# Expert weights by partition in the order of use, and the last rows of down loaded once

## The diff under test

`gate_up` reaches the kernel laid out anew: for each expert and partition one run of 4 x 384 floats (6144 bytes), in place of four runs of 1536 bytes, with the columns in the order gate 0 to 127, up 0 to 127, gate 128 to 191, up 128 to 191. The rounding and the rests read it without a permutation. The last 64 rows of `down` are loaded once. `w2hl` holds their rounded part on partitions 0 to 63 and their rest on 64 to 127; `twice` holds the rounded last hidden values on both halves, `twice_l` their rest on 64 partitions. So rounded x (rounded, rest) is one matmul, and rest x rounded is one over 64 rows; rest x rest of these 64 rows is no longer added. Each of the two operations that split `down` becomes two, of 512 elements per partition.

```diff
+        w2hl = sb("w2hl", [P, 2, D], F32R)
-        rest = sb("rest", [P, 2, CAP], F32R)
+        twice = sb("twice", [P, 2, CAP], F32R)
+        twice_l = sb("twice_l", [H2, 2, CAP], F32R)
...
-                sp.dma_start(w1[:, e % RAW, :, :], gate_up[e].rearrange("(k p) f -> p k f", p=P))\
+                sp.dma_start(w1[:, e % RAW, :, :], gate_up[e].rearrange("p (k f) -> p k f", k=KD))\
...
-                wait(sp, w2l_ready, e - RAW + 1)
+                wait(sp, w2l_ready, 2 * (e - RAW + 1))
                 sp.dma_start(w2[:, e % RAW, 0, :], down[e, 0:P, :]).then_inc(w2_loaded[e % RAW], 16)
-                for part in range(2):
-                    sp.dma_start(w2[part * H2:(part + 1) * H2, e % RAW, 1, :], down[e, P:, :])\
-                        .then_inc(w2_loaded[e % RAW], 16)
+                sp.dma_start(w2[0:H2, e % RAW, 1, :], down[e, P:, :]).then_inc(w2_loaded[e % RAW], 16)
...
-                    terms = ((hh, w2h, 0), (hh, w2l, 0), (hl, w2h, 0), (rest, w2h, 1), (rest, w2l, 1))
+                    terms = ((hh[:, s, cols], w2h[:, s, :]), (hh[:, s, cols], w2l[:, s, :]), (hl[:, s, cols], w2h[:, s, :]),
+                             (twice[:, s, cols], w2hl[:, s, :]), (twice_l[:, s, cols], w2hl[0:H2, s, :]))
...
-                    act.activation(packed(w1h[:, e % 2, :, :], part), halves(w1[:, e % RAW, :, :], part), ACT.Copy)\
-                        .then_inc(w1h_ready, 1)
+                    cols = part_cols(part)
+                    act.activation(w1h[:, e % 2, :, cols], w1[:, e % RAW, :, cols], ACT.Copy).then_inc(w1h_ready, 1)
...
-                act.activation(w2h[:, e % 2, :, :], w2[:, e % RAW, :, :], ACT.Copy).then_inc(w2h_ready, 1)
+                act.activation(w2h[:, e % 2, :], w2[:, e % RAW, 0, :], ACT.Copy).then_inc(w2h_ready, 1)
+                act.activation(w2hl[0:H2, e % 2, :], w2[0:H2, e % RAW, 1, :], ACT.Copy).then_inc(w2h_ready, 1)
...
-                dve.tensor_tensor(w2l[:, e % 2, :, :], w2[:, e % RAW, :, :], w2h[:, e % 2, :, :].bitcast(F32), ALU.subtract)\
+                dve.wait_ge(w2h_ready, 2 * e + 1)
+                dve.tensor_tensor(w2l[:, e % 2, :], w2[:, e % RAW, 0, :], w2h[:, e % 2, :].bitcast(F32), ALU.subtract)\
                     .then_inc(w2l_ready, 1)
+                dve.wait_ge(w2h_ready, 2 * e + 2)
+                dve.tensor_tensor(w2hl[P - H2:, e % 2, :], w2[0:H2, e % RAW, 1, :], w2hl[0:H2, e % 2, :].bitcast(F32),
+                                  ALU.subtract).then_inc(w2l_ready, 1)
...
+    gate, up = np.split(get("L0_ffn_gate_up_proj").reshape(EXPERTS, KD, P, 2 * HID), 2, 3)
+    gate_up = np.concatenate([gate[..., :P], up[..., :P], gate[..., P:], up[..., P:]], 3)
...
-        "gate_up": get("L0_ffn_gate_up_proj"),
+        "gate_up": gate_up.transpose(0, 2, 1, 3).reshape(EXPERTS, P, KD * 2 * HID),
```

More of the change, by code:

```diff
@@ L1404, in experts @@
         w2 = sb("w2", [P, RAW, 2, D])
-        w2h = sb("w2h", [P, 2, 2, D], F32R)
-        w2l = sb("w2l", [P, 2, 2, D], F32R)
+        w2h = sb("w2h", [P, 2, D], F32R)
+        w2l = sb("w2l", [P, 2, D], F32R)
+        w2hl = sb("w2hl", [P, 2, D], F32R)
         sg = sb("sg", [P, 2, 2 * CAP])
         hid = sb("hid", [P, 2, 2 * CAP])
-        hh = sb("hh", [P, 2, 2 * CAP], F32R)
+        hh = sb("hh", [P, 2, CAP], F32R)
         hl = sb("hl", [P, 2, CAP], F32R)
-        rest = sb("rest", [P, 2, CAP], F32R)
+        twice = sb("twice", [P, 2, CAP], F32R)
+        twice_l = sb("twice_l", [H2, 2, CAP], F32R)
         ye = sb("ye", [P, YE, CJ, D])
@@ L1448, in has, with part_cols @@
             return 0 <= e < EXPERTS
[L1450 to L1456, removed]
+        def part_cols(part):
+            return slice(0, 2 * P) if part == 0 else slice(2 * P, W1)
         def until_added(eng, e):
@@ L1537, in second_product @@
                 pe.wait_ge(hh_ready, 3 * (e + 1))
-                pe.wait_ge(w2l_ready, e + 1)
+                pe.wait_ge(w2l_ready, 2 * (e + 1))
                 for j in range(CJ):
@@ L1541, in second_product @@
                     cols = slice(j * P, (j + 1) * P)
-                    terms = ((hh, w2h, 0), (hh, w2l, 0), (hl, w2h, 0), (rest, w2h, 1), (rest, w2l, 1))
-                    for n, (h, w, part) in enumerate(terms):
-                        ins = pe.matmul(out_ps[j][:, :], h[:, s, cols], w[:, s, part, :],
-                                        start=(n == 0), stop=(n == len(terms) - 1))
+                    terms = ((hh[:, s, cols], w2h[:, s, :]), (hh[:, s, cols], w2l[:, s, :]), (hl[:, s, cols], w2h[:, s, :]),
+                             (twice[:, s, cols], w2hl[:, s, :]), (twice_l[:, s, cols], w2hl[0:H2, s, :]))
+                    for n, (h, w) in enumerate(terms):
+                        ins = pe.matmul(out_ps[j][:, :], h, w, start=(n == 0), stop=(n == len(terms) - 1))
                     ins.then_inc(out_done, 1)
@@ L1579, in round_first @@
                 for part in range(2):
-                    act.activation(packed(w1h[:, e % 2, :, :], part), halves(w1[:, e % RAW, :, :], part), ACT.Copy)\
-                        .then_inc(w1h_ready, 1)
+                    cols = part_cols(part)
+                    act.activation(w1h[:, e % 2, :, cols], w1[:, e % RAW, :, cols], ACT.Copy).then_inc(w1h_ready, 1)
             def round_second(e):
-                act.wait_ge(w2_loaded[e % RAW], 48 * (e // RAW + 1))
+                act.wait_ge(w2_loaded[e % RAW], 32 * (e // RAW + 1))
                 wait(act, out_done, CJ * (e - 1))
-                act.activation(w2h[:, e % 2, :, :], w2[:, e % RAW, :, :], ACT.Copy).then_inc(w2h_ready, 1)
+                act.activation(w2h[:, e % 2, :], w2[:, e % RAW, 0, :], ACT.Copy).then_inc(w2h_ready, 1)
+                act.activation(w2hl[0:H2, e % 2, :], w2[0:H2, e % RAW, 1, :], ACT.Copy).then_inc(w2h_ready, 1)
             def gates(e):
@@ L1599, in round_hidden @@
                 act.wait_ge(hid_ready, 2 * e + 1)
-                act.activation(hh[:, s, 0:CAP], hid[:, s, 0:CAP], ACT.Copy).then_inc(hh_ready, 1)
+                act.activation(hh[:, s, :], hid[:, s, 0:CAP], ACT.Copy).then_inc(hh_ready, 1)
                 act.wait_ge(hid_ready, 2 * e + 2)
-                act.activation(hh[P - H2:, s, CAP:], hid[P - H2:, s, CAP:], ACT.Copy).then_inc(hh_ready, 1)
-                act.activation(rest[0:H2, s, :], hid[P - H2:, s, CAP:], ACT.Copy).then_inc(hh_ready, 1)
+                act.activation(twice[P - H2:, s, :], hid[P - H2:, s, CAP:], ACT.Copy).then_inc(hh_ready, 1)
+                act.activation(twice[0:H2, s, :], hid[P - H2:, s, CAP:], ACT.Copy).then_inc(hh_ready, 1)
             act.wait_ge(weights_ready, 1)
@@ L1630, in first_rests @@
                     dve.wait_ge(w1h_ready, 2 * e + part + 1)
-                    dve.tensor_tensor(packed(w1l[:, e % 2, :, :], part), halves(w1[:, e % RAW, :, :], part),
-                                      packed(w1h[:, e % 2, :, :], part).bitcast(F32), ALU.subtract).then_inc(w1l_ready, 1)
+                    cols = part_cols(part)
+                    dve.tensor_tensor(w1l[:, e % 2, :, cols], w1[:, e % RAW, :, cols], w1h[:, e % 2, :, cols].bitcast(F32),
+                                      ALU.subtract).then_inc(w1l_ready, 1)
             def second_rests(e):
-                dve.wait_ge(w2h_ready, e + 1)
-                dve.tensor_tensor(w2l[:, e % 2, :, :], w2[:, e % RAW, :, :], w2h[:, e % 2, :, :].bitcast(F32), ALU.subtract)\
+                dve.wait_ge(w2h_ready, 2 * e + 1)
+                dve.tensor_tensor(w2l[:, e % 2, :], w2[:, e % RAW, 0, :], w2h[:, e % 2, :].bitcast(F32), ALU.subtract)\
                     .then_inc(w2l_ready, 1)
+                dve.wait_ge(w2h_ready, 2 * e + 2)
+                dve.tensor_tensor(w2hl[P - H2:, e % 2, :], w2[0:H2, e % RAW, 1, :], w2hl[0:H2, e % 2, :].bitcast(F32),
+                                  ALU.subtract).then_inc(w2l_ready, 1)
             def gated(e):
@@ L1652, in hidden_rests @@
                 dve.wait_ge(hh_ready, 3 * e + 1)
-                dve.tensor_tensor(hl[:, s, :], hid[:, s, 0:CAP], hh[:, s, 0:CAP].bitcast(F32), ALU.subtract)\
+                dve.tensor_tensor(hl[:, s, :], hid[:, s, 0:CAP], hh[:, s, :].bitcast(F32), ALU.subtract)\
                     .then_inc(hl_ready, 1)
                 dve.wait_ge(hh_ready, 3 * e + 2)
-                dve.tensor_tensor(rest[P - H2:, s, :], hid[P - H2:, s, CAP:], hh[P - H2:, s, CAP:].bitcast(F32),
+                dve.tensor_tensor(twice_l[:, s, :], hid[P - H2:, s, CAP:], twice[P - H2:, s, :].bitcast(F32),
                                   ALU.subtract).then_inc(hl_ready, 1)
```

## What the kernel has to compute

```python
logits = x @ router_weight.T
topw, topi = top_k(softmax(logits), 8);  topw = topw / sum(topw)
xe = zeros(64, 256, 512).at[flat_e, pos].set(x_rep, mode='drop')   # 256 places for each expert
gu = einsum('ech,ehf->ecf', xe, gate_up_proj)                      # 64 x 512 x 384
g, u = split(gu, 2, axis=-1)
h = silu(g) * u                                                    # 192 wide
ye = einsum('eci,eih->ech', h, down_proj)                          # 64 x 192 x 512
y = sum over the token's 8 experts of ye * topw
```

## Where the time went without the edit

| | |
|---|---|
| time, median of 3 (lowest to highest) | 1477.35 us (1475.09 to 1482.3) |
| the profiled execution's own time | 1480.94 us |
| its span | 1479.1 us |
| TensorE busy, share of the span | 78% |
| VectorE | 74% |
| GpSimd | 71% |
| ScalarE | 56% |
| moved by the DMA engines | 238.85 MB |
| mean granted TensorE clock | 0.854 of full speed |

### Profiler output for the unedited kernel

How to read it: one execution, slowest core, us unless ns; L and a number is a source line. 1 busy time by engine, 2 the same in 40 slices (tenths; PEclk the granted TensorE clock), 3 DMA queues, 4 the chain that set the end, 5 groups by cost and what they waited for, 6 DMA issues and landing times. The chain is left out here.

```text
span 1479.1 us, 19248 instructions
## 1 busy us (share of the span) xinstructions
PE 1158.0 (78%) x6450; PEld 769.2 (52%) x6450; DVE 1101.6 (74%) x1485; ACT 833.7 (56%) x1392; POOL 1043.1 (71%) x804
## 2 busy tenths in 40 slices
PE   6489989869887699688764404999999999999940
PEld 2244334534344344344331304998888888888840
DVE  2579969799787998788955303987878787887746
ACT  5365666545665258563331103887778777777733
POOL 1688677877999879999886163676777667677642
PEclk9679988879877889779766556999999999999985
DMA  6518223412243312533110107999999999999968
GB/s 232 137 43 261 58 65 92 143 50 60 57 108 103 83 32 57 143 100 72 29 29 1 57 1 238 260 301 292 292 297 295 294 295 291 294 286 289 283 109 328
DMA packets 124513, 238.85 MB, mean 161 GB/s; under 512 B 19184, under 2 KB 52336, under 8 KB 123776
## 3 DMA queue, kind: packets, MB, share of 16 engines
q1 hardware_dynamic: 91648, 170.37, 39.7%
q0 software_dynamic: 32768, 67.26, 19.2%
HBM read 151.58 MB, written 52.43 MB: 138 GB/s over the span
## 5 line engine op out<-in xcount | busy, mean ns | idle before, releaser
L1132 DVE TENSOR_TENSOR_SCAN hst<-hst,dbu 128x512 f32<-128x512 f32 x256 | 299.3, 1215 | 116.3 <-POOL dbu L948 87.7
L948 POOL TENSOR_TENSOR dbu<-rep,bc 128x1024 f32<-128x1024 f32 x128 | 302.0, 2361 | 76.5 <-PE y_ps L355 36.3
L1497 POOL DMA_INDIRECT sum_rows<-ye,tokens x128 | 205.2, 1603 | 120.8 <-ACT ye L1567 90.1
L355 PE MATMUL y_ps<-dbu,cs 128*32 128x512 f32 x512 | 168.6, 743 | 100.6 <-DVE dbu L1138 69.1
L721 ACT ACTIVATE hst<-rep,small_sb 128x512 f32<-128x512 f32 x256 | 165.9, 685 | 83.0 <-DVE dbu L1138 78.0
L1489 POOL DMA_INDIRECT xe<-x_rows,tokens x128 | 159.1, 1243 | 55.9 <-issue 37.2
L393 PE MATMUL ring<-wqkv,xT 128*128 128x512 f32 x384 | 178.4, 609 | 0.6 <-DVE x2T L1220 0.5
L1631 DVE TENSOR_TENSOR w1l<-w,w1h 128x1024 fp32r<-128x1024 f32 (+1 forms) x128 | 117.1, 956 | 78.9 <-ACT w1h L1580 77.0
L1047 POOL DMA_INDIRECT slot_table<-pairs,idx_s x128 | 127.9, 999 | 64.9 <-DVE idx_s L1285 32.4
L1529 PE MATMUL low<-xh,w1h 128*128 128x256 f32 x512 | 151.0, 295 | 12.5 <-issue 11.0
L1138 DVE TENSOR_TENSOR dbu<-hst,bc 128x1024 f32<-128x1024 f32 x128 | 156.7, 1224 | 4.4
(11 more groups left out here) (182 smaller groups left out, 2674.0 us busy)
## 6 DMA issues: line engine op xcount, KB each, us to landing
w<-in_gate_up SPq DMA_DIRECT2D x64, 768.0 KB, 17.6
rep<-made SPq DMA_DIRECT2D x256, 128.0 KB
w<-in_down SPq DMA_DIRECT2D x64, 256.0 KB, 5.6
w<-in_down SPq DMA_DIRECT2D x128, 128.0 KB, 9.3
bc<-bc_rows SPq DMA_DIRECT2D x64, 128.0 KB, 3.2
rows<-sum_rows SPq DMA_DIRECT2D x8, 1024.0 KB, 12.9
sum_rows<-x2T SPq DMA_DIRECT2D x1, 4608.0 KB, 16.6
xT<-in_x_turned SPq DMA_DIRECT2D x16, 256.0 KB, 3.2
```

The lines of the kernel that those rows point to most:

```text
L355: ins = pe.matmul(y_ps[rows, :], sel, dbu[:, n % WORK, g, :], start=(k == 0), stop=(k == QUADS - 1))
L948: pool.tensor_tensor(dbu[:, n % WORK, :, :], rep[:, i % 2, :, 1, :], bc[:, k, 0, :].unsqueeze(1).broadcast_to([P, 2, T]), ALU.mult).then_i ...
L1132: dve.tensor_tensor_scan(h, h, dbu[:, n % WORK, i, :], 0.0, ALU.mult, ALU.add).then_inc(scanned, 1)
L1497: pool.indirect_dma_start(sum_dram[e % SUMS], bass.IndirectOffsetOnAxis(ap=tokens[:, e, j:j + 1], axis=0), ye[:, e % YE, j, :], None, comp ...
```

## Measured

The edit cost 0.97% of the run time.

The changed kernel takes 1492.16 us (median of 5, 1490.9 to 1493.18), against 1476.09 us before (median of 5): a ratio on record of 1.0097 with a 95% interval of 1.0073 to 1.0121 (the two medians alone give 1.0109). It is slower by 1%. The profiled execution took 1492.55 us, its span is 1490.8 us.

A forecast was written before the change was run, and what follows sets the result against it. The prediction took transfers to bound the expert stage, with TensorE's floor of 7.53 us close below. Fewer bytes and some remaining waiting take the step from 8.04 to 7.62 us; 63 periods save 26 us: 1451 us, range 1441 to 1464.

The forecast's parts named there:

- What bounds the stage: Expert stage: transfers end TensorE's waits; a step takes 8.04 us, of which TensorE needs 7.53 us.
- Matmul counts stay the same.: TensorE in the expert stage: 54 operations per expert, 8 transposes and 36 and 10 matmuls, unchanged; its floor 7.53 us.
- The bytes: Expert transfers: 128 of 2304 KB per expert go, taking the step from 8.04 to 7.59 us by bytes alone.
- possible extra: Hardware queue: gate_up's fourfold longer runs may shorten its packet time further, unpriced; below 7.53 us TensorE ends the gain.
- Some waiting stays: I take 7.62 us.: Expert step: with the limits of transfers and TensorE so close, some waiting stays, so 7.62 us per step.
- The split rounding: Rounding of down: two half-length operations on ScalarE and VectorE, some 0.15 us more on each, which have slack.
- The way to the other side: Expert stage: ScalarE and VectorE's loop sets the period; 0.15 us over 63 periods costs 9.5 us: 1487 us; slower 0.04.

## Review

### Why the prediction was wrong

The forecast was 1451 us, faster by 26 us; the kernel became 16 us slower.

The main cause is one matmul in five of the second product, two per expert. The change makes the last matmul of each half of that product one over 64 rows, among matmuls over 128. Going to 64 rows and back, TensorE loads no weights ahead, and loses 0.37 us on average, twice per expert: its own time for a step (one expert) is 8.25 us in place of 7.50. With that matmul padded to 128 rows by zeros and all else as in the change, the kernel took 1446.22 us, 31 us less than before. With that one matmul cut to 64 rows in the kernel before, and nothing else of the change, it took 1491.79 us, as slow as the whole change. With the two matmuls over 64 rows of an expert put next to each other in the changed kernel, it took 1471.47 us, at 7.91 us a step.

- **What bounds the stage.** The prediction said that transfers end the waits and that TensorE needs only 7.53 us (its floor) of a step of 8.04. This was right: by the spacing of the operation with which ScalarE takes out each expert's result, the step before was 8.05 us, with faster transfers of `gate_up` alone it was 7.68 us, and the padded kernel runs at 7.50 us with TensorE busy throughout.
- **"Matmul counts stay the same."** This step failed. The count does stay the same, at 54 per expert, but the prediction took from it that TensorE's floor stays at 7.53 us, and priced all ten matmuls of the second product at the pace of 0.23 us that it had read between matmuls over 128 rows. Around the one over 64 rows the starts are 0.32, 0.43 and 0.34 us apart. The floor went up by 0.75 us, more than the 0.5 us of waiting that there was to gain. In the trace of before no matmul over fewer rows stands among these, so its price here could not be read; that the shape was new to this stream could, and an earlier stage of that trace holds a sign of the cost (the lines below this list). The Trainium skill's page "TensorEngine Tiling (Array Packing)", section "Key Properties", states that changing the tiling mode, not just the tile, drains TensorE; its section "Available Configurations" lists 64 rows as a mode other than 128. The traces agree as far as the weight loads show it: TensorE's weight loader stands 0.36 us ahead of the 64-row load and 0.25 us behind it, and two 64-row matmuls side by side pay once.
- **The bytes.** The prediction took 128 of 2304 KB off, came from 8.04 to 7.59 us, and left the longer runs of `gate_up` as a possible extra. The extra was nearly as large as what it counted: the new layout alone, with every byte still loaded, brought the step from 8.05 to 7.68 us and the time to 1460.63 us. Both together reach TensorE's floor. What the fewer bytes give by themselves is not shown, as no run has them in the old layout.
- **"Some waiting stays: I take 7.62 us."** Too careful. Without the 64-row matmul the step is 7.50 us, and the gain would have been 31 us, not 26.
- **The split rounding.** Splitting `down` into rounded value and rest by two operations in place of one was said to add 0.15 us each to ScalarE and VectorE, harmless. The sizes nearly hold: 0.19 us on ScalarE (two operations of 0.616 us for one of 1.044) and 0.15 us on VectorE (two of 0.685 for one of 1.218), and the padded kernel carries both at 7.50 us per step. The way to the other side that the prediction named, the loop of ScalarE and VectorE setting the step and the time at 1487 us, comes close to the measured time, but for a reason that the padded kernel refutes.

The sign in the trace of before, the loads of weights in an earlier stage, over 128, then 16, then 128 rows:

```profile
622.45 0.19 PEld L393 LDWEIGHTS ring<-wqkv,xT 128*128 128x128 f32 x1 [0.24 <-issue]
623.40 0.29 PEld L384 LDWEIGHTS ring<-xdbl,dt_wT 16*128 16x128 f32 x2 [0.76 <-issue]
623.93 0.18 PEld L384 LDWEIGHTS ring<-xdbl,dt_wT 16*128 16x128 f32 x1 [0.24 <-issue]
624.36 0.18 PEld L384 LDWEIGHTS ring<-xdbl,dt_wT 16*128 16x128 f32 x1 [0.24 <-issue]
625.31 0.99 PEld L470 LDWEIGHTS ring<-cs,y 128*128 128x128 f32 x8 [0.76 <-issue]
```

In a series over one number of rows the loader stands 0.24 us ahead of a load, also where only the tensors change (at 154.80 us); at both changes of the number it stands 0.76 us, and the profile names nothing that it waited for. No run changed that stage, so that the number of rows is the reason there too is not shown.

### What to carry to other kernels

A matmul costs what its neighbours make of it: before a stream of equal shapes gets one over fewer rows, ask whether padding it with zeros keeps the stream whole, and if it must stay, put the matmuls of that shape next to each other. A gain against a bound is limited by the next engine's time after the change, not before it: work that time out again, shape by shape. A busy share of 100% does not say how much the engine does: TensorE was at 100% with 656 matmuls in 100 us in the changed kernel, and with 728 once its matmuls over 64 rows were padded.

### What the runs showed of the hardware

- Changing the number of rows of a matmul from 128 to 64 and back costs 0.37 us on average at the granted clock of 1.00 with these shapes (512 columns, fp32r): half of the 0.75 us by which steps with two such changes and with none differ; with one, the two matmuls over 64 rows being adjacent, it was 7.91 us, 0.41 above none.
- In the two products of an expert, weight loads over 128 rows run under the matmul before them, which takes the same 128 rows (in the changed kernel a load begins at 1204.99 us, with the matmul of 1204.99). What stops this is a different number of rows: ahead of a load over 64 rows the loader stands 0.36 us. The Trainium skill's page "TensorE: Matmul & The Clock Gate", Part 3, section "The mechanism", says in one sentence that a load overlaps matmuls in flight only when the row group differs, and in another that a load to the background weight buffer is pulled ahead too. The first does not fit the loads here, and the measurement decides; which buffer they went to no run shows.
- The busy share of the DMA engines is no measure of a limit by itself: between 1100 and 1200 us it was 1.01 in the changed kernel, where TensorE waited for no transfer, and 1.07 both before and with the new layout alone, at 296 and 307 GB/s. What ended the waits told more.
